# The stages of a second attention and its shared expert behind the last chunk: an order of their own

**Profile.** The page is one execution under the profiler, slowest core; times in us unless marked ns, Lnnn a source line. Parts: engine busy times, 40 slices in busy tenths (PEclk is TensorE's granted clock), DMA queues, the critical chain, the costliest instruction groups (busy, mean ns, idle before and its releaser), DMA issues.

```text
span 1639.0 us, 34162 instructions
## 1 busy us (share of the span) xinstructions
PE 1517.8 (93%) x8312; PEld 824.3 (50%) x8312; DVE 1280.3 (78%) x3548; ACT 1184.2 (72%) x2466; POOL 697.3 (43%) x974
## 2 busy tenths in 40 slices
PE   5999999999999999999989999999989999785994
PEld 2333333333333333333347878777755666553663
DVE  5899999999999999989985777777758666434875
ACT  2688888888888888888877777777735666563764
POOL 2124333344334444324343333444425555433876
PEclk7899999999999999999999999999999999887998
DMA  5233333223232332352100000000030011116552
GB/s 138 66 86 88 84 85 96 80 78 90 82 93 77 91 85 78 85 154 56 35 8 7 1 1 0 0 0 0 13 95 1 35 48 55 54 73 171 158 158 60
DMA packets 83649, 109.22 MB, mean 67 GB/s; under 512 B 15948, under 2 KB 48978, under 8 KB 83553
## 3 DMA queue, kind: packets, MB, share of 16 engines
q1 hardware_dynamic: 76960, 91.01, 20.0%
q0 software_dynamic: 6400, 16.82, 2.9%
q10 hardware_dynamic: 192, 0.26, 0.1%
HBM read 63.24 MB, written 40.08 MB: 63 GB/s over the span
## 4 chain that ended last, share of the span: by engine, by line
PE 73%; DVE 11%; issue 5%; ACT 4%; POOL 2%; DMA 1%; SPq 1%; DVEq 0%; ACTq 0%; POOLq 0%
PE PS L1037 19%; PE PS L589 14%; PE PS L610 12%; DVE bmax L857 5%; PE PS L600 4%; PE PS L620 3%; PE PS L1731 3%; PE PS L625 2%; PE PS L1692 2%; PE PS L1693 2%; PE PS L1747 1%; PE PS L1641 1%; PE PS L649 1%; PE PS L1705 1%; PE PS L651 1%
## 5 line engine op out<-in xcount | busy, mean ns | idle before, releaser
L857 DVE TENSOR_REDUCE bmax<-PS 128x8 f32<-128x512 f32 x1024 | 651.0, 682 | 53.6 <-PE PS L589 51.3
L706 ACT ACTIVATE EX<-PS 128x512 f32<-128x512 f32 x1024 | 564.2, 604 | 104.0 <-PE PS L600 94.8
L589 PE MATMUL PS<-KR,QR 33*128 33x512 f32 x1024 | 409.3, 469 | 34.0 <-DVE bmax L857 24.3
L600 PE MATMUL PS<-QR,KR 64*128 64x512 f32 x1024 | 396.9, 460 | 1.6 <-ACT EX L706 1.5
L589 PEld LDWEIGHTS PS<-KR,QR 33*128 33x128 f32 x1024 | 166.6, 189 | 348.3 <-DVE bmax L857 296.9
L610 PE MATMUL PS<-EX,VS 128*9 128x512 f32 x2048 | 270.1, 600 | 0.6 <-ACT EX L706 0.6
L600 PEld LDWEIGHTS PS<-QR,KR 64*128 64x128 f32 x1024 | 161.9, 185 | 11.2 <-ACT EX L706 10.2
L1037 PE MATMUL PS<-pA,wb 128*128 128x512 f32 x640 | 151.5, 393 | 0.0
L793 POOL TENSOR_TENSOR m_diff<-m_prev,m_all 128x16 f32<-128x16 f32 x64 | 14.3, 224 | 311.8 <-DVE m_all L869 311.8
L1212 ACT ACTIVATE gelud<-PS,scales 128x512 f32<-128x512 f32 x128 | 88.2, 689 | 64.0 <-PE PS L1037 63.8
L1037 PEld LDWEIGHTS PS<-pA,wb 128*128 128x128 f32 x640 | 118.5, 188 | 23.7
(11 more groups left out here) (235 smaller groups left out, 2734.2 us busy)
## 6 DMA issues: line engine op xcount, KB each, us to landing
QR<-q_scr SPq DMA_DIRECT2D x254, 64.0 KB, 2.5
KR<-k_scr SPq DMA_DIRECT2D x254, 64.0 KB, 2.5
X<-row_scr SPq DMA_DIRECT2D x72, 192.5 KB, 2.4
k_scr<-partsB SPq DMA_DIRECT2D x45, 256.0 KB, 2.9
q_scr<-partsB SPq DMA_DIRECT2D x30, 256.0 KB, 2.9
X<-in_L_attn_x SPq DMA_DIRECT2D x16, 256.0 KB, 2.9
X<-x SPq DMA_DIRECT2D x16, 256.0 KB, 2.4
xB<-in_L_attn_x SPq DMA_DIRECT2D x14, 256.0 KB, 3.3
```

The lines of the kernel that those rows point to most:

```text
L589: pe.matmul(PS[:, bank_of(i, n), :], QR[rows, i, h // 2, t * P:(t + 1) * P], KR[rows, i, h // 2, :], start=True, stop=True).then_inc(tile_ ...
L600: pe.matmul(PS[:, RING3 + bank_of(j, n), :], KR[rows, j, h // 2, kt * P:(kt + 1) * P], QR[rows, j, h // 2, :], start=True, stop=True).then ...
L706: act.activation(EX[:, n % (2 * HG), :], PS[:, RING3 + bank_of(j, n), :], ACT.Exp, scale=SCALE).then_inc(ex_set, 1)
L857: dve.tensor_reduce(bmax[:, i % 2, n, :], PS[:, bank_of(i, n), :].rearrange("p (b k) -> p b k", k=BLK), AX_X, ALU.max).then_inc(tile_max, 1)
```

**Old kernel.**

| what | before |
|---|---|
| median of 3 runs | 1636.04 us (1634.22 to 1638.75) |
| the profiled execution, its own time | 1641.01 us |
| its span | 1639.0 us |
| TensorE matmul busy, share of the span | 1517.8 us, 93% |
| VectorE, ScalarE, GpSimd busy | 1280.3, 1184.2, 697.3 us |
| mean granted TensorE clock | 0.964 |
| TensorE's idle wait that ends iteration 15 (start of the eight iterations) | 1395.5 us |
| last scatter of rows begins | 1486.0 us |
| first transpose of the tiles behind it | 1495.1 us |

**Task.**

```python
# second attention
q, k, v = jnp.split(x @ w_qkv, 3, axis=-1)          # 8 heads of 16
kv = jnp.cumsum(fft(k) * fft(v), axis=1)
vals = ifft(kv * conj(fft(q))).real.reshape(b, s, d)
x = x + _layernorm(vals @ w_out)
# second feed-forward, on the layernorm of x
shared_out = _swiglu(x, shared_gate, shared_up, shared_down)
logits = x @ gate_w.T
top_id = jnp.argmax(logits, axis=-1)
score = jax.nn.sigmoid(jnp.max(logits, axis=-1))
xs = x * score[:, None]                              # each row goes to the one expert of top_id
...
return (shared_out + routed_out).reshape(b, s, h)
```

**Change tried.** The loop of `run_stages` now ends with iteration 15, and a new function `run_last` runs iterations 16 on with a list of its own for each engine. In that list the first shared layer stands ahead: ahead of `turn`, `ranks` and all others on TensorE, behind `moe_rows` and `out_rows` on ScalarE, behind `residual` on VectorE. On ScalarE the copy of the shared expert's result into `row` is a stage of its own (`assemble_shared`), in the new list behind `copy_logits`. The lists of iterations 0 to 15 keep the order that they had.

```diff
@@ -37,7 +37,15 @@
 
 
 
-    for c in range(n + max(lag for lag, _ in stages)):
+    for c in range(n):
+        for lag, stage in stages:
+            if 0 <= c - lag < n:
+                stage(c - lag, (c - lag) % ring)
+
+
+def run_last(eng, n, stages, ring=2):
+
+    for c in range(n, n + max(lag for lag, _ in stages)):
         for lag, stage in stages:
             if 0 <= c - lag < n:
                 stage(c - lag, (c - lag) % ring)
@@ -1706,11 +1714,11 @@
                                            sdn[:, f, :], start=(f == 0), stop=(f == FB1 - 1))
                     mm.then_inc(ys_done, 1)
                 run_stages(pe, NCH, [(0, project), (6, ranks), (4, turn), (1, combine), (2, output), (5, logits),
-                                     (SHARED_LAG + 1, lambda c, s: shared_rows(c, s) if c + SHARED_LAG + 1 < NCH else None),
-                                     (SHARED_LAG, shared_in),
-                                     (SHARED_LAG + 1, lambda c, s: shared_rows(c, s) if c + SHARED_LAG + 1 >= NCH else None),
+                                     (SHARED_LAG + 1, shared_rows), (SHARED_LAG, shared_in),
                                      (1, lambda c, s: turn_x4(PAIRS - 1, 0) if c == 0 else None),
                                      (2, lambda c, s: turn_x4(PAIRS - 1, 1) if c == 0 else None)])
+                run_last(pe, NCH, [(SHARED_LAG, shared_in), (4, turn), (6, ranks), (1, combine), (2, output), (5, logits),
+                                   (SHARED_LAG + 1, shared_rows)])
 
                 experts = {}
 
@@ -1839,23 +1847,21 @@
                         n = c * NT + t
                         act.activation(row[:, s, t, 0:E], tile_of(AO, c, t), ACT.Identity,
                                        scale=score[:, n:n + 1]).then_inc(row_set, 1)
+
+                def assemble_shared(c, s):
                     act.wait_ge(ys_done, c + 1)
                     act.copy(row[:, s, :, E:2 * E],
                              PS[:, 5, :].rearrange("p (t e) -> p t e", t=NT)).then_inc(row_set, 1)
 
-                def silu_where(last):
-
-                    return lambda c, s: shared_silu(c, s) if (c + SHARED_LAG >= NCH) == last else None
-
-                def logits_where(last):
-
-                    return lambda c, s: copy_logits(c, s) if (c + 5 >= NCH) == last else None
-
                 run_stages(act, NCH, [(0, copy_k), (4, moe_rows), (3, out_rows), (0, copy_q), (6, copy_ranks), (4, copy_xT),
-                                      (5, logits_where(True)), (SHARED_LAG, silu_where(True)), (6, scores),
+                                      (6, scores),
                                       (1, lambda c, s: copy_x4(PAIRS - 1, 0) if c == 0 else None),
                                       (2, lambda c, s: copy_x4(PAIRS - 1, 1) if c == 0 else None),
-                                      (SHARED_LAG + 1, assemble), (5, logits_where(False)), (SHARED_LAG, silu_where(False))])
+                                      (SHARED_LAG + 1, assemble), (SHARED_LAG + 1, assemble_shared), (5, copy_logits),
+                                      (SHARED_LAG, shared_silu)])
+                run_last(act, NCH, [(4, moe_rows), (3, out_rows), (SHARED_LAG, shared_silu), (6, copy_ranks), (4, copy_xT),
+                                    (6, scores), (SHARED_LAG + 1, assemble), (5, copy_logits),
+                                    (SHARED_LAG + 1, assemble_shared)])
 
                 def copy_xT7(j):
                     act.wait_ge(turned7, j + 1)
@@ -1908,8 +1914,10 @@
                     for k in range(2):
                         pool.tensor_tensor(p34[:, s, k, :], qq[:, s, k, :], csum[:, s, :],
                                            ALU.mult).then_inc(p34_set, 1)
-                run_stages(pool, NCH, [(3, lambda c, s: rstd(ln4)(pool, c)), (1, spectra),
-                                       (2, lambda c, s: rstd(lnC)(pool, c)), (SHARED_LAG + 1, scatter)])
+                pool_stages = [(3, lambda c, s: rstd(ln4)(pool, c)), (1, spectra),
+                               (2, lambda c, s: rstd(lnC)(pool, c)), (SHARED_LAG + 1, scatter)]
+                run_stages(pool, NCH, pool_stages)
+                run_last(pool, NCH, pool_stages)
 
                 def inverse_std(j):
                     if j % 2 == 0:
@@ -2074,8 +2082,11 @@
                                       (1, lambda c, s: x4_rows(PAIRS - 1, 1) if c == 0 else None), (3, residual), (3, moe_stats), (1, scan), (2, out_stats),
                                       (3, lambda c, s: ln_bias(dve, c, ln4))]
                            + routing + [(2, lambda c, s: ln_bias(dve, c, lnC)),
-                                        (SHARED_LAG, shared_gate),
-                                        (NCH + 6, lambda c, s: plan() if c == 0 else None)])
+                                        (SHARED_LAG, shared_gate)])
+                run_last(dve, NCH, [(3, residual), (SHARED_LAG, shared_gate), (3, moe_stats), (1, scan), (2, out_stats),
+                                    (3, lambda c, s: ln_bias(dve, c, ln4))]
+                         + routing + [(2, lambda c, s: ln_bias(dve, c, lnC)),
+                                      (NCH + 6, lambda c, s: plan() if c == 0 else None)])
 
                 def take_idx(j):
                     dve.wait_ge(row_in[j % RING], ROWS_FROM[j % RING] + j // RING * 16 + 16)
```

**Forecast.** A ring of waits between TensorE and ScalarE bounds iterations 16 on, scatters behind 1460 us: 19 us less, about 1 us returned by GpSimd's queue, sum 18 us less, 1618 us, between 1610 and 1628.

**Effect.** Change in run time: -1.3%.

| what | before | changed |
|---|---|---|
| median | 1637.39 us (4 runs, 1634.22 to 1638.85) | 1614.76 us (4 runs, 1612.14 to 1619.10) |
| ratio, 95% interval | | 0.9867 [0.9838, 0.9896] |
| span of the profiled execution | 1639.0 us | 1617.3 us |
| TensorE matmul busy | 1517.8 us | 1505.1 us |
| VectorE, ScalarE, GpSimd busy | 1280.3, 1184.2, 697.3 us | 1279.7, 1184.5, 697.4 us |

The kernel is 22.6 us faster. The work of VectorE, ScalarE and GpSimd is the same; TensorE's busy time falls, by 12.7 us, although it runs the same 8312 matmuls.

The account below looks back on a forecast made before the run.

Parts of the forecast that it names:

- Where the time goes: Iterations 16 and later, about 1395 to 1487 us: the time moves only by what this stretch loses.
- The ring: Iterations 16 on: TensorE waits 11.1 us for rows to turn, ScalarE 21.7 us for the first shared layer, each bounding the other.
- The clock: The 60 us from 1400 us: idle time lowers TensorE's clock; 48.5 busy us are about 38 us at full clock.
- the ring's term: The 60 us from 1400 us: 19 us less with the shared layer filling TensorE's wait for the turned rows.
- The 3 us held back for ScalarE: Same 60 us: 19 us taken instead of 22, since ScalarE's own list with table loads comes near TensorE's.
- the ceiling of 22 us: The 60 us from 1400 us: the most they could lose, with about 38 us of TensorE work at full clock.
- Behind the ring: Behind 1460 us: scatters bind, 5.0 us a chunk; GpSimd's queue and two slots of rows return about 1 us.
- The way to the other side: Eight iterations: early shared layer delays turns, logits, ranks; Silu delays copies; one microsecond more each, 1644 us; slower 0.05.

**Why the prediction was right.**

The main cause: in the iterations behind the last chunk TensorE and ScalarE waited for each other in turn, because the first shared layer, whose input had long been there, stood at the end of TensorE's list. It now stands ahead, and fills the wait for ScalarE's normalised rows. In the first five iterations behind the last chunk TensorE's idle time fell from 13.5 to 3.3 us, and the same matmuls took 41.2 us instead of 52.7, since the granted clock was 0.96 instead of 0.79; together 21.7 us, where the medians differ by 22.6 us. With TensorE's new order alone the kernel took 1622.6 us, 15.5 us less than the 1638.2 us before; with the turn (the transposition of these rows) put back ahead of the shared layer, 10.3 us of the gain were gone.

- Where the time goes: the prediction said that all of it would come from the stretch of about 90 us behind the last chunk. Right: from the start of that stretch to the last scatter it fell from 90.7 to 67.9 us, 22.8 us, and the 152 to 153 us behind it stayed. Ahead of it the changed kernel's profile lies 1.8 us behind that of the kernel before, which is scatter between executions.
- The ring: the prediction read the 11.1 us of TensorE's waits for the rows that it turns and the 21.7 us of ScalarE's waits for the shared layer as one ring. Right: the first went to 0, the second to 6.0 us, with 5.3 us new for the second shared layer.
- The clock: the prediction took 48.5 busy us at a clock of 0.79 for 38 us of work. Right within 1 us: five whole iterations took 52.7 busy us before, which times 0.79 would be 41.7, and 40.7 us at a clock of 1.00 in the kernel with TensorE's order alone. Filling matmuls in the old order, which move no stage, brought 9.0 us.
- The size of the ring's term was 19 us, and 21.7 us were measured. The 3 us held back for ScalarE were about right: TensorE still waits 3.2 us there for ScalarE's copy of the ranks, behind the Silu and its table load. What was too small was the ceiling of 22 us, because it was counted over 60 us from 1400 us on, while the five iterations began at 1395.3 us and took 66.2 us. Over them the ceiling is 66.2 less 40.7, 25.5 us; of the 3.8 us that are missing from it, 3.3 are idle time and the rest is clock.
- Behind the ring, the prediction expected 1 us of the gain to be given back in GpSimd's queue of scatters. That part fell from 24.4 to 23.3 us instead. These 2 us and the 2.7 us of the ring's term are the difference between the 18 us that were forecast and the 22.8 us that the stretch lost. The scatters of the last three chunks are issued back to back in both kernels, in 14.4 and 14.3 us; what lies ahead of them is 1 us shorter.
- ScalarE's and VectorE's lists were not priced by themselves. Without them TensorE waits 5.9 us for VectorE's gate ahead of the shared layer; they are worth about 7 us, 1622.6 less 1615.4 (TensorE's order alone, and all new lists without the split of ScalarE's assembly). About half of it lies in the five iterations (48.0 and 44.6 us), most of the rest between them and the last scatter (26.1 and 23.6 us). The split of the assembly brought nothing that can be measured: with the copy back in one piece the kernel took 1615.4 us, within its noise of 1614.8.
- The way to the other side (the shared layer delays turns and ranks, and the Silu holds up the copies behind it) is visible as those 3.2 us, and as a dip of the clock to 0.91 behind the longest of them; together that is 3.8 us, less than the 4.3 us that one of the five iterations saves on average.

Here the Trainium skill, page "ScalarE: Activation LUTs", section "What ACT_TABLE_LOAD costs", bears on the part held back for ScalarE: it gives about 1283 ns for a load of the tables. The traces agree, 1.28 us each. The page adds a drain of about 1380 ns to each switch; none shows here, as the copy ahead of the load at 1438.75 us ends 0.02 us before it and the sigmoid begins 0.01 us behind it.

**What to carry to other kernels.**

When a software pipeline drains, its bound changes: TensorE, for which the trace shows no wait in the 95 us ahead of iteration 16, was caught in a ring with ScalarE from there on. Give the drain an order of its own, and on the engine that waits at the head of an iteration put first the stage whose inputs are oldest; here that was shown for TensorE. On TensorE price the idle time twice, once as time and once as the clock that may fall behind it, and count whole iterations, not round windows.

**What the runs showed of the hardware.**

The granted clock does not follow from the length of a single wait. Before, a wait of 2.04 us was followed by half clock: behind the turn that followed it, the row of two matmuls of the combination took 1.92 us, where the changed kernel's takes 1.10. In the kernel with TensorE's order alone a wait of 2.83 us for the gate was followed by full clock:

```profile
1428.36 1.10 PE L1700 MATMUL PS<-XT,sgu 128*128 128x512 f32 x2 [2.83 <-DVE qq L2043]
```

With the turn ahead of the shared layer there were four waits of 2.2 us each at the same place of four iterations, and only the first was followed by half clock. What makes the difference, no run here tells apart. The Trainium skill, page "TensorE: Matmul & The Clock Gate", section "Part 1: The HAM clock gate (the "warmup" mystery)", says that the gate goes by how busy TensorE has recently been and knows two levels, 1.2 and 2.4 GHz. The two levels agree with the 0.86 and 1.71 us from one row of shared matmuls to the next. So a term for the clock is best taken as a range: in one order of the same work five iterations were granted 0.79, in four others 0.96 to 1.00.
